# A fused decoder layer: scores and values over four array quadrants, the mask added by TensorE, the maximum taken from PSUM, the last group's order changed

## What was changed

In the attention, the 32 score products of a tile are no longer issued sequence by sequence. They go round the four 64x64 quadrants of the array; the bank of PSUM is set by the half of the rows (the head's parity), and the side of the output by the pair of heads. Before them, TensorE writes the mask, now kept in bfloat16, into both banks with an identity matrix. VectorE takes the maximum from PSUM and subtracts it on the way to SBUF; its two additions of the mask and GpSimd's subtraction are gone. The value products go round the quadrants too. The transposition of the layer norm's result, with its copies and its remainder, moves from the end of step n to step n+1. In the last feed-forward group the up products of the last two units come before the other work of unit 16, VectorE makes the remainders of these two units, the last residual is added and turned in halves over two banks, and VectorE normalises half of the last tiles.

```diff
-        maskb = sb("maskb", [P, B, S])
+        maskb = sb("maskb", [P, B, S], BF16)
...
+        def place(h):
+            return h % 2 * HP + h // 4 * 2 + h // 2 % 2
...
 # GpSimd, step
-                if t.live:
-                    m, st = sm[t.slot].rearrange("p h b k -> p (h b) k"), stat[t.slot]
-                    pool.wait_ge(dve_max, t.n(1, 1))
-                    tt(m, m, over(st[:, 0, :], [P, H, S], 2), ALU.subtract).then_inc(pool_sub, 1)
...
 # VectorE, step
-                    for b in range(2):
-                        dve.wait_ge(pe_s, t.n(2, b + 1))
-                        mb = ...
-                        tt(sm[t.slot][:, :, b, :], bank(2 + b).rearrange("p (h k) -> p h k", h=HP), over(mb, [P, HP, S], 1), ALU.add).then_inc(dve_masked, 1)
-                    dve.wait_ge(dve_masked, t.n(2, 2))
-                    red(stat[t.slot][:, 0, :], sm[t.slot].rearrange("p h b k -> p (h b) k"), AX.X, ALU.max).then_inc(dve_max, 1)
+                    dve.wait_ge(pe_s, t.n(1, 1))
+                    scores = bank(2, 2).rearrange("p (h k) -> p h k", h=H)
+                    red(stat[t.slot][:, 0, :], scores, AX.X, ALU.max).then_inc(dve_max, 1)
+                    dve.wait_ge(dve_max, t.n(1, 1))
+                    tt(sm[t.slot].rearrange("p c b k -> p (c b) k"), scores, over(stat[t.slot][:, 0, :], [P, H, S], 2), ALU.subtract).then_inc(dve_sub, 1)
...
 # TensorE, step: scores and values
-                    for b in range(2):
...
-                        for h in range(H):
-                            rows = slice(h % 2 * DK, (h % 2 + 1) * DK)
-                            last = mm(bank(2 + b)[(h % 2) * S:(h % 2 + 1) * S, (h // 2) * S:(h // 2 + 1) * S], qt[rows, h // 2, tokens], kt[rows, h // 2, tokens], start=True, stop=True)
-                        last.then_inc(pe_s, 1)
+                    for odd in range(2):
+                        mm(bank(2 + odd), ident16[:, :], over(maskb[:, 2 * n:2 * n + 2, :].rearrange("p b k -> p (b k)"), [P, HP // 2, 2 * S], 1), start=True, stop=False)
+                    for i in range(2 * H):
+                        odd, side, b, four = (i + i // 2) % 2, i % 2, i // 4 % 2, i // 8
+                        rows, pair = slice(odd * DK, (odd + 1) * DK), 2 * four + side
+                        tokens = slice(s % 2 * P + b * S, s % 2 * P + (b + 1) * S)
+                        last = mm(bank(2 + odd)[side * S:(side + 1) * S, (2 * four + b) * S:(2 * four + b + 1) * S], qt[rows, pair, tokens], kt[rows, pair, tokens], start=False, stop=i >= 2 * H - 4)
+                    last.then_inc(pe_s, 1)
...
-                        for h in range(H):
-                            last = mm(bank(4 + b)[...], v_sl[t2.two][keys, h, :], at[t2.two][keys, h, :], start=True, stop=True)
-                        last.then_inc(pe_o, 1)
+                    for i in range(2 * H):
+                        b, h = (i + i // 2) % 2, i // 4 * 2 + i % 2
+                        keys = slice(b * S, (b + 1) * S)
+                        last = mm(bank(4 + b)[...], v_sl[t2.two][keys, h, :], at[t2.two][keys, place(h), :], start=True, stop=True)
+                    last.then_inc(pe_o, 2)
...
+                def x2_turned(m=n - LAGS):
+                    if m in x2_turned_in(n):
+                        pe.wait_ge(dve_x2, m + 1)
+                        ...
+                        tr(bank(7)[:, 2 * P:3 * P], x2_sl[m % 2][:, :], ident).then_inc(pe_x2t, 1)
...
 # VectorE, tail of the feed-forward
+                for g, c in DVE_LOWS:
+                    dve.wait_ge(act_inhi, g * NC + (c + 1))
+                    dve.wait_ge(pe_down, g * NC + (c + 1 - 3))
+                    tt(in_lo[c % 3], inner_sl[c % IN_SLOTS], f32(in_hi[c % IN_SLOTS]), ALU.subtract).then_inc(dve_inlo, 1)
                 plus_x2(NG - 1)
                 final_stats(NG - 1, range(TPG))
+                ...
+                for j in range(TPG // 2, TPG):
+                    ts(fin[:, j, :], bank(fin_bank(g, j))[:, j * P:(j + 1) * P], fmv[:, j, 0:1], frs[:, j:j + 1], ALU.subtract, ALU.mult).then_inc(dve_fin, 1)
```

More of the change, by code:

```diff
@@ L235, in decoder @@
         act_wvhi, pool_wvlo, dve_maskb, pe_ctxt, act_ctxt, pool_ctxlo, pe_z, act_z, dve_zq, pe_v = sems("act_wvhi pool_wvlo dve_maskb pe_ctxt act_ctxt pool_ctxlo pe_z act_z dve_zq pe_v")
-        dve_v, pe_x2t, act_x2t, pool_x2lo, pe_at, act_at, pe_s, dve_masked, dve_max = sems("dve_v pe_x2t act_x2t pool_x2lo pe_at act_at pe_s dve_masked dve_max")
-        pool_sub, act_exp, dve_sum, dve_guard, dve_rinv, pool_norm, pe_o, act_ot = sems("pool_sub act_exp dve_sum dve_guard dve_rinv pool_norm pe_o act_ot")
+        dve_v, pe_x2t, act_x2t, pool_x2lo, pe_at, act_at, pe_s, dve_max = sems("dve_v pe_x2t act_x2t pool_x2lo pe_at act_at pe_s dve_max")
+        dve_sub, act_exp, dve_sum, dve_guard, dve_rinv, pool_norm, pe_o, act_ot = sems("dve_sub act_exp dve_sum dve_guard dve_rinv pool_norm pe_o act_ot")
         pe_wo, dve_res, dve_mv, pool_ve, pool_rs, dve_x2, pe_wffn, act_whi, pool_wlo, pe_gate = sems("pe_wo dve_res dve_mv pool_ve pool_rs dve_x2 pe_wffn act_whi pool_wlo pe_gate")
@@ L240, in decoder @@
         dve_inner, act_inhi, pool_inlo, pe_down, dve_y, pe_fin, dve_fmv, pool_fv, pool_frs, act_fin = sems("dve_inner act_inhi pool_inlo pe_down dve_y pe_fin dve_fmv pool_fv pool_frs act_fin")
+        pool_fnm, dve_fin, dve_inlo = sems("pool_fnm dve_fin dve_inlo")
         def some(count):
@@ L297, in weights_of, with x2_turned_in @@
                 do(k)
+        def x2_turned_in(n):
+            return [m for m in (n - LAGS - 1, n - LAGS) if 0 <= m < NT and n == (m + LAGS + 1 if m + LAGS < NT - 1 else m + LAGS)]
         def routed_at(n):
@@ L316, in decoder @@
         DOWN, FIN = 6, 7
+        X2_BEHIND = 1
         LOGITS_LATE, ROUTE_LATE = (0, 9), (0, 10)
@@ L320, in decoder, with fin_bank @@
         SHARE_UNITS = {2: (1, 16), 3: (1, 17)}
+        DVE_LOWS = ((NG - 1, NC - 2), (NG - 1, NC - 1))
         def squared(g, c):
             return g * NC + c in ROUTING_LATE and c % 2 == 1 and c < NRC
+        def fin_bank(g, j):
+            return share_bank(NG - 1, 0) if g == NG - 1 and j >= TPG // 2 else FIN
         def comb_bank(g):
@@ L385, in _ @@
                 sp.dma_start(ctx_sl[n % ATT_SLOTS][:, :], ctx_tiles[n]).then_inc(in_ctx[n % ATT_SLOTS], 16)
-            with sp.Fori(0, NG) as g:
+            with sp.Fori(0, NG - 1) as g:
                 sp.wait_ge(act_fin, g * TPG + TPG)
                 sp.dma_start(out_tiles[bass.ds(g, 1)].rearrange("g p j d -> (g p) j d"), fin).then_inc(out_stored, 16)
+            sp.wait_ge(act_fin, NG * TPG - TPG // 2)
+            sp.wait_ge(dve_fin, TPG // 2)
+            sp.dma_start(out_tiles[NG - 1], fin).then_inc(out_stored, 16)
             sp.wait_ge(out_stored, 16 * (NG + 1))
@@ L428, in norm_rstd @@
                 pool.wait_ge(dve_fmv, g * TPG + TPG)
-                tt(fnm[:, :], fmv[:, :, 0], minus[:, 0:TPG], ALU.mult)
                 tt(frs[:, :], fmv[:, :, 1], eps[:, 0:TPG], ALU.add).then_inc(pool_fv, 1)
+                tt(fnm[:, :], fmv[:, :, 0], minus[:, 0:TPG], ALU.mult).then_inc(pool_fnm, 1)
                 pool.wait_ge(pool_fv, g * 2 + 1)
@@ L433, in norm_rstd @@
                 pool.wait_ge(pool_fv, g * 2 + 2)
+                pool.wait_ge(pool_fnm, g + 1)
                 tt(fnm[:, :], fnm[:, :], frs[:, :], ALU.mult).then_inc(pool_frs, 1)
@@ L456, in unit @@
             def unit(g, c):
+                if (g, c) in DVE_LOWS:
+                    return
                 pool.wait_ge(act_inhi, g * NC + (c + 1))
@@ L473, in step, with x2_rest @@
                 t, t1, t3 = (Tile(q, s, lag) for lag in (0, 1, 3))
+                def x2_rest(m):
+                    if m in x2_turned_in(q * ATT_SLOTS + s):
+                        cols = slice(m * P, (m + 1) * P)
+                        pool.wait_ge(act_x2t, 2 * m + 2)
+                        tt(x2t_lo[:, cols], x2t[:, cols], f32(x2t_hi[:, cols]), ALU.subtract).then_inc(pool_x2lo, 1)
                 if q * ATT_SLOTS + s in (8, 12, 16):
@@ L494, in step @@
                     marks()
+                x2_rest(n - LAGS - 1)
                 weights_of(n, 0, weights_rest)
                 weights_of(n, 1, weights_rest)
-                if t.live:
-                    m, st = sm[t.slot].rearrange("p h b k -> p (h b) k"), stat[t.slot]
-                    pool.wait_ge(dve_max, t.n(1, 1))
-                    tt(m, m, over(st[:, 0, :], [P, H, S], 2), ALU.subtract).then_inc(pool_sub, 1)
-                if t3.live:
-                    pool.wait_ge(act_x2t, t3.n(2, 2))
-                    tt(x2t_lo[:, t3.cols(P)], x2t[:, t3.cols(P)], f32(x2t_hi[:, t3.cols(P)]), ALU.subtract).then_inc(pool_x2lo, 1)
+                if n >= NT - 1:
+                    x2_rest(n - LAGS)
                 if q == 0:
@@ L613, in final_norm @@
                 for j in tiles:
```

(95 more changed lines are left out.)

1 line of the change is left out of this document (removed).

## The program it belongs to

```python
# cross-attention
q = (query_sequence @ Wq + bq).reshape(b, tq, H, DQ)
kv = key_value_sequence @ Wkv + bkv
k = kv[..., :H * DK].reshape(b, tkv, H, DK)
v = kv[..., H * DK:].reshape(b, tkv, H, DV)
scores = jnp.einsum('bqhd,bkhd->bhqk', q, k) / jnp.sqrt(jnp.float32(DK))
scores = jnp.where(key_value_padding_mask[:, None, None, :], neg_inf, scores)
scores = jnp.where(causal[None, None, :, :], scores, neg_inf)
attn = jax.nn.softmax(scores, axis=-1)
out = jnp.einsum('bhqk,bkhd->bqhd', attn, v).reshape(b, tq, H * DV)
return out @ Wo + bo
...
# feed-forward: 32 experts of 64, 6 of them weighted per token, and a shared one of 256
h = _relu2(jnp.einsum('th,eih->tei', x, up_w))
h = h * combine[:, :, None]
moe_out = jnp.einsum('tei,ehi->th', h, down_w)
shared = _relu2(x @ shared_up_w.T) @ shared_down_w.T
return (moe_out + shared).reshape(B, S, H)
...
x = _layernorm(x + _L0_attn_ref(...))
x = _layernorm(x + _L0_xattn_ref(...))
x = _layernorm(x + _L0_ffn_ref(...))
```

## Baseline

| what | value |
|---|---|
| median of 3 runs | 392.12 us (389.08 to 392.41) |
| the profiled execution | 389.15 us, span 387.1 us, mean granted clock 0.984 |
| busy over the span | TensorE 339.8 us, VectorE 304.9, ScalarE 208.9, GpSimd 222.9 |
| 100 to 140 us (attention) | TensorE 39.09 us, VectorE 28.24, ScalarE 19.55, GpSimd 20.68 |
| 180 to 220 us (attention with routing) | TensorE 38.26 us, VectorE 33.23, ScalarE 16.68, GpSimd 16.68 |
| 240 to 280 us (last steps, first units) | TensorE 34.54 us, VectorE 37.04, ScalarE 25.64, GpSimd 24.00 |
| 320 to 360 us (feed-forward) | TensorE 39.91 us, VectorE 33.97, ScalarE 28.08, GpSimd 32.48 |
| two steps, 114.00 to 138.76 us | TensorE 23.86 us, VectorE 18.38, ScalarE 11.87, GpSimd 12.90 |
| L501, GpSimd's subtraction of the maximum | 16 times, mean 1905 ns |

### One profiled run, no edit

One profiled execution on the slowest core, in us unless ns is written; L12 is line 12 of the kernel. 1 busy time (PEld: TensorE's weight loads), 2 busy tenths in 40 slices (PEclk: granted clock), 3 DMA queues, 4 the chain that ended last, 5 costly groups with the idle time before them and its releaser, 6 DMA issues.

```text
span 387.1 us, 9136 instructions
## 1 busy us (share of the span) xinstructions
PE 339.8 (88%) x3621; PEld 271.2 (70%) x3621; DVE 304.9 (79%) x667; ACT 208.9 (54%) x393; POOL 222.9 (58%) x241
## 2 busy tenths in 40 slices
PE   0498977999999999899998998869988899999991
PEld 0224656899999899898898986636656577776760
DVE  3978787776677778896878869889999988978942
ACT  3354373543545444344252566556785686686661
POOL 0448276465726466155352665476766687897891
PEclk9999999999999999998999999899999999999997
DMA  3990040000000000000000000000000010010011
GB/s 77 324 264 15 2 125 2 15 2 15 4 2 15 2 15 3 2 3 2 2 4 0 3 3 2 2 0 0 1 3 0 1 30 0 0 29 0 2 29 27
DMA packets 11852, 9.91 MB, mean 26 GB/s; under 512 B 1401, under 2 KB 10402, under 8 KB 11810
## 3 DMA queue, kind: packets, MB, share of 16 engines
q1 hardware_dynamic: 11810, 9.33, 8.2%
HBM read 8.28 MB, written 1.05 MB: 24 GB/s over the span
## 4 chain that ended last, share of the span: by engine, by line
PE 47%; DVE 31%; POOL 10%; ACT 6%; issue 4%; DMA 1%; SPq 1%; DVEq 0%; ACTq 0%; POOLq 0%
PE psum L1063 6%; PE psum L1065 5%; PE psum L1064 5%; PE psum L1325 4%; DVE cst L975 3%; POOL att_a L501 3%; PE psum L1174 3%; PE psum L1175 3%; PE psum L1176 3%; PE psum L1284 3%; PE psum L1335 3%; DVE att_d L920 3%; PE psum L1198 2%; PE psum L1082 2%; DVE v L969 2%
## 5 line engine op out<-in xcount | busy, mean ns | idle before, releaser
L461 POOL TENSOR_TENSOR parts<-nat,parts 128x512 fp32r<-128x512 f32 x48 | 61.8, 1297 | 19.6 <-ACT parts L620 15.8
L1063 PE MATMUL psum<-parts 128*128 128x256 f32 (+1 forms) x160 | 51.9, 324 | 7.1 <-ACT att_d L628 3.5
L1064 PE MATMUL psum<-parts 128*128 128x256 f32 (+1 forms) x160 | 49.5, 309 | 0.0
L1065 PE MATMUL psum<-parts 128*128 128x256 f32 (+1 forms) x160 | 49.4, 309 | 0.0
L598 ACT ACTIVATE att_d<-psum 128x512 f32<-128x512 f32 x61 | 36.4, 597 | 22.3 <-PE psum L1065 21.4
L484 POOL TENSOR_TENSOR lnst<-lnst,eps 128x1 f32<-128x1 f32 x16 | 3.1, 192 | 78.7 <-DVE lnst L996 78.7
L1174 PE MATMUL psum<-parts 128*128 128x512 f32 x72 | 39.0, 542 | 2.9 <-DVE att_d L896 1.9
L920 DVE TENSOR_TENSOR att_d<-psum,att_d 128x512 f32<-128x512 f32 x53 | 36.5, 689 | 6.0 <-ACT att_d L598 5.4
L501 POOL TENSOR_TENSOR att_a<-att_a,cst 128x1024 f32<-128x1024 f32 x16 | 30.5, 1906 | 18.1 <-DVE cst L1041 17.9
L1063 PEld LDWEIGHTS psum<-parts 128*128 128x128 f32 x160 | 31.6, 197 | 10.9 <-ACT att_d L628 4.1
L1063 PE MATMUL psum<-x2t_hi,parts 128*128 128x512 f32 x72 | 31.7, 440 | 6.5 <-DVE nat L934 2.7
(11 more groups left out here) (201 smaller groups left out, 872.6 us busy)
## 6 DMA issues: line engine op xcount, KB each, us to landing
x_sb<-x SPq DMA_DIRECT2D x4, 256.0 KB, 6.1
ctx<-ctx SPq DMA_DIRECT2D x16, 64.0 KB, 2.0
out<-att_d SPq DMA_DIRECT2D x4, 256.0 KB, 2.7
att_a<-L_xattn_Wq SPq DMA_DIRECT2D x1, 512.0 KB
att_a<-L_xattn_Wkv SPq DMA_DIRECT2D x1, 512.0 KB
att_c<-L_xattn_Wkv SPq DMA_DIRECT2D x1, 512.0 KB, 6.6
bv_b<-L_xattn_bkv SPq DMA_DIRECT2D x1, 512.0 KB, 7.8
wo_sb<-L_xattn_Wo SPq DMA_DIRECT2D x1, 512.0 KB, 9.2
```

Of the source, the lines that this page charges most:

```text
L461: tt(in_lo[c % 3], inner_sl[c % IN_SLOTS], f32(in_hi[c % IN_SLOTS]), ALU.subtract).then_inc(pool_inlo, 1)
L1063: mm(out, w[0], v[0], start=True, stop=False)
L1064: mm(out, w[1], v[0], start=False, stop=False)
L1065: return mm(out, w[0], v[1], start=False, stop=True)
```

## Measured

The kernel now needs 5.4% less time.

The changed kernel takes 369.7 us (median, 369.28 to 370.19), against 390.73 us for the kernel before in the same series: a ratio of 0.9462, 95% interval 0.9408 to 0.9516. The profiled executions have spans of 368.2 and 387.1 us. In the ratios of this document, executions over 1.5% above the fastest of their kernel are left out; only the kernel with the rotation alone had any, three of its ten.

The account below looks back on a forecast made before the run. TensorE was taken to set the pace up to about 240 us, but not in the first steps, with VectorE 90% loaded in routing steps. Sum: 392 - 19 (tiles) + 5 (first and routing steps) - 3 (end) = 375 us, between 367 and 388.

Parts of the forecast that it names:

- TensorE sets the pace, so shorter blocks pay.: Attention up to about 240 us: TensorE, busy 39.09 us of 100 to 140 us, sets the pace; net 1.2 us a tile.
- Four quadrants overlap, 1.1 us a block.: Score and value blocks of 64 instructions: about 1.1 us each instead of about 2.0, saving 1.7 us a tile.
- The rival: Score and value blocks: in-order starts and two blocking passes keep 64 at 2.0 us; near 396 us; slower by over 1%: 0.06.
- The mask costs two times 0.23 us.: Mask on TensorE, each tile: two bfloat16 matmuls of 512 columns at 0.23 us each.
- VectorE stays level, the subtraction costs 1.22 us.: VectorE, each tile: gives up two masked additions of 0.68 us, gets a maximum subtraction over 1,024 elements at 1.22 us.
- 19 us in 16 tiles, less 5 for the first steps and those with routing.: Attention: 1.2 us a tile saves 19 us; 5 given back in routing steps (VectorE 90% loaded) and first steps.
- The drain gains nothing.: The drain, where VectorE is busy for 37.04 us of 40: no gain.
- The tail gives 3 us.: Kernel's end: GpSimd's last two subtractions, 2.54 us, go to VectorE at about 0.7 each; halved additions and normalisation overlap: 3 us.

## Looking back

### Why the prediction was right, and which steps of it missed

The forecast was 375 us in a range of 367 to 388, and faster; the kernel takes 369.7 us.

**The main cause.** The gain of 21.0 us is the joint work of two parts, neither of which gives much alone. One is the rotation of the 64x64 products over four quadrants, which takes a block of 64 instructions from about 1.9 to 1.0 us. The other is a shorter chain from a tile's scores to its exponentials: GpSimd's subtraction of the maximum, 1.9 us a tile in its middle, is gone from it, and so are VectorE's two mask additions. Measured:

| | products on two quadrants | products rotating over four |
|---|---|---|
| mask on VectorE, subtraction on GpSimd (as before) | 390.7 us (the kernel before) | 390.8 us (385.8 and 386.1 in the two executions with a granted clock of 0.98) |
| mask on VectorE, subtraction on VectorE | not run | 388.2 us |
| mask on VectorE, exponentials of the scores as they are, without the subtraction | not run | 368.1 us |
| mask on TensorE, subtraction on VectorE (as changed, with the new turning and tail) | 388.6 us | 369.7 us |

The runs shared several series; the kernel before had medians of 390.4 and 391.9 us in the others.

The kernels in the column on the right differ in how long the operations between a tile's last score and its exponentials take. As before they are two mask additions (1.30 us), the maximum (1.23) and GpSimd's subtraction (1.91), 4.4 us. With the subtraction on VectorE they are 1.3, 1.2 and 1.4, 3.9 us. Without the subtraction they are 2.5 us, and as changed (maximum and subtraction of 1.2 us each) 2.4 us. The first two kernels take 390.8 and 388.2 us, the last two 368.1 and 369.7. The first and the third differ in GpSimd's subtraction alone, and their executions at a granted clock of 0.98 took 386 and 368 us, so about 18 us are the subtraction's and the rest is the lower clock's. Without it VectorE's waits for the exponential fall from 9.8 to 1.3 us. For the row with the subtraction on VectorE, the chain, VectorE's added load and TensorE's lower clock (0.95 to 0.96) are not parted.

**"TensorE sets the pace, so shorter blocks pay."** Half right, and this is the step that failed. TensorE was busy for 39.09 us of 40, and without the rotation the rest of the change gives only 0.5% (388.6 us). But the chain behind the scores was nearly as long. With the rotation alone, TensorE has 22.8 us less work and waits instead, among others 15.0 us for VectorE's normalised residual, which comes behind the sums in VectorE's program, and the sums wait for the exponential, and the exponential for GpSimd's 1.9 us. The same two steps take 24.76 us in the kernel before, 24.45 with the rotation alone and 21.64 after the change. The prediction noted that GpSimd loses 1.9 us a tile and gave this no value in its sum. It is what makes the rest pay: without these 1.9 us the same rotation gives 368.1 us. So the forecast of 375 us is right for the whole change, whose parts move together, and part of that is luck: its reason, TensorE's shorter blocks, would have forecast the same for the rotation alone, where it fails.

**"Four quadrants overlap, 1.1 us a block."** Right, and a little better: 0.99 us for the scores and 1.04 for the values. One reading was off: the prediction has scores and values on two diagonal quadrants before, but only the scores were; the values ran through one half of the rows with alternating column halves. Their pace was much the same, 1.90 us for 64 instructions. The rival, that a quadrant's two passes hold up the next quadrant and the pace stays at 31 ns, is refuted by the 15.5 ns an instruction.

**"The mask costs two times 0.23 us."** It takes 0.52 us of TensorE a tile, close to the 0.46 forecast, which was read from another bfloat16 product of 512 columns. What it costs the kernel is less than that: without the mask matmuls it takes 369.0 us, 0.7 less, where 8.3 us of TensorE's work went. After the change TensorE's time is no longer the only one that counts.

**"VectorE stays level, the subtraction costs 1.22 us."** Right, 1.225 us against the 1.36 of the two mask additions. With the mask left on VectorE and the subtraction put there as well, VectorE has 321.6 us of work instead of 300.6, and the kernel takes 388.2 us. That speaks for moving the mask too, though this kernel also lacks the new tail, reads the scores for maximum and subtraction from SBUF, and has the lower clock.

**"19 us in 16 tiles, less 5 for the first steps and those with routing."** The net was near, its parts were not. From tile 4 to tile 15, 14.4 us are gained, on average 1.31 a tile instead of 1.2, but unevenly: pairs of tiles gain between 1.6 and 4.7 us. In the pair with 4.7 us the kernel before had a granted clock of 0.50 from 177 to 180 us, so some 1.5 us of it, as an estimate, is the clock's. The first four tiles give nothing: tile 2's scores even start 2.1 us later. The first scores wait 1.84 us for the mask. The banks of the scores now stay occupied through the maximum and the subtraction (the wait for them, 0.74 us at one place, becomes 2.73), and behind that wait TensorE runs for 3.4 us at the lower clock, which costs it about 1.5 us by the distances of its products.

**"The drain gains nothing."** Wrong: from the scores to the values of tile 15, 20.24 us become 17.75. VectorE was busy for 37.04 us of 40 there, and the prediction took that for a limit. The stretch begins with score and value blocks and with GpSimd's subtraction, which are shorter or gone; that this is the reason was read from the traces and not run.

**"The tail gives 3 us."** Right in kind, 2.1 in size: from the last weights' product to the end, 18.28 us become 16.16. GpSimd's one remaining subtraction still stands in the chain (1.31 us). This was read from the two traces and not run by itself.

**The turning of the residual a step later** was in the change and not in the sum. Put back, the kernel takes 370.0 us, so it gives nothing measurable here.

It is left open how much of the gain comes from moving the mask against the smaller parts (the maximum read from PSUM, VectorE's new order, the tail): they were not run one by one on the four-quadrant kernel. Nor was the shorter chain without the subtraction run on two quadrants.

### What to carry to other kernels

A busy share of 98% (39.09 us of 40) does not say that work taken from that engine comes back as time: look for the longest chain through the other engines in the same steps, and price it beside. Here a rotation that halves TensorE's blocks was worth 1% at most until 1.9 us a tile left the chain. Moving that work to VectorE, which is in the same chain and still added the mask, shortened the chain by half a microsecond and was worth as little (388.2 us). An engine that saves work and then waits can also lose its clock, so a part of what was saved is lost twice. When two changes are each tried alone and each gives nothing, try them together before both are dropped.

### What the runs showed of the hardware

- Float32 products of 64x64 that rotate over four quadrants run at 15.5 to 16.2 ns an instruction, those over two (diagonal, or two column halves) at 27 to 32 ns.
- A subtraction of 1,024 elements on VectorE takes 1225 ns with its large operand in PSUM. With both operands in SBUF it took 1224 ns at the least, 1374 ns on average and 2.25 us where a GpSimd operation of 1.30 us ran. The Trainium skill, "SBUF — State Buffer", Who interferes with whom, says that a VectorE instruction with two inputs in SBUF contends with a GpSimd instruction that reads SBUF, and one with at most one does not; both measurements agree.
- Behind a wait of 2.73 us in the changed kernel TensorE's granted clock was 0.50 (1.2 GHz) from 62 to 64 us, with starts 0.21 us apart instead of 0.12. With the rotation alone, executions at a mean clock of 0.98 took 386 us and those at 0.95 to 0.966 took 389 to 393.
- Two bfloat16 matmuls of 512 columns can open the float32 banks into which the float32 products then accumulate, for 0.52 us in all.
